# Two array copies of a two-layer graph kernel: from the start into the first edge loop

## What was changed

`ord16` and `ordE` are copied ahead of the first loop only up to row 5,792. The other 94,208 rows follow in 23 pieces of 4,096 rows, one at the head of each of the first 23 turns of eight steps, each piece as one transfer per array on SyncE's queue; a piece is issued after the one before it has landed. If the edges were unsorted, the pieces would go to an unused second half of the buffers. SyncE reads the 16 start positions of a turn into registers at once, where it read them one by one.

```diff
+COPIED = 23
+FIRST = E - COPIED * 4096
...
-        def turns(eng, k, body, after, midway=None):
+        def turns(eng, k, body, after, copy=None):
+            if copy:
+                copy(0)
             for u in range(UN):
                 body(u, u, 0)
-            if midway:
-                with eng.Fori(1, FIRST) as i:
+            if copy:
+                with eng.Fori(1, COPIED) as i:
+                    copy(i)
                     for u in range(UN):
                         body(i * UN + u, u, i)
-                midway()
-            with eng.Fori(FIRST if midway else 1, WHOLE[k]) as i:
+                eng.wait_ge(s_more, 16 * 2 * COPIED)
+            with eng.Fori(COPIED if copy else 1, WHOLE[k]) as i:
...
-            sp.dma_start(same(ord16[0:E, :], 1250), same(edge_attr_16, 1250)).then_inc(s_ident, 16)
+            sp.dma_start(same(ord16[0:FIRST, :], 1448), same(edge_attr_16[0:FIRST, :], 1448)).then_inc(s_ident, 16)
...
+            starts = [sp.alloc_register(f"start{n}") for n in range(16)]
             def load_rows(s, u, turn):
+                if u == 0:
+                    sp.load(starts, start_i[0][0:1, bass.ds(s * 2, 16)])
...
-                    at_ = bass.ds(piece(sp, 0, s, h), PIECE[0])
+                    at_ = bass.ds(sp.snap(starts[u * 2 + h], min_val=0, max_val=E), PIECE[0])
...
-            turns(sp, 0, load_rows, 0, lambda: sp.wait_ge(s_ident64[1], 16))
+            aside = sp.value_load(flag_i[0:1, 1:2], min_val=0, max_val=E + STEP)
+
+            def copy(i):
+                if not isinstance(i, int):
+                    sp.wait_ge(s_more, i * (16 * 2))
+                    sp.sem_inc(passed[0], 1)
+                r = i * 4096 + FIRST
+                for to, frm, n in ((ordE, edge_attr_64, 64), (ord16, edge_attr_16, 64)):
+                    sp.dma_start(to[bass.ds(r + aside, 4096), :].rearrange("(a r) w -> a (r w)", r=n),
+                                 frm[bass.ds(r, 4096), :].rearrange("(a r) w -> a (r w)", r=n)).then_inc(s_more, 16)
+            turns(sp, 0, load_rows, 0, copy)
...
-            pool.dma_start(same(ordE[0:first, :], 16, 1024), same(edge_attr_64[0:first, :], 16, 1024)).then_inc(s_ident64[0], 16)
-            pool.dma_start(same(ordE[first:E, :], 70, 1136), same(edge_attr_64[first:E, :], 70, 1136)).then_inc(s_ident64[1], 16)
+            pool.dma_start(same(ordE[0:FIRST, :], 16, 1448), same(edge_attr_64[0:FIRST, :], 16, 1448)).then_inc(s_ident64, 16)
...
+                    ts(flag_i[0:1, 1:2], banks[0:1, 0, 0, 430:431], 1.0, float(E + STEP), ALU.min, ALU.mult)
```

More of the change, by code:

```diff
@@ L67 @@
 HALF = 12
-FIRST = 5
+COPIED = 23
+FIRST = E - COPIED * 4096
 def gnn_kernel(nc, x, src, dst, edge_attr_16, edge_attr_3, edge_attr_4, edge_attr_64, node_vec1,
@@ L82, in gnn_kernel @@
         table = nc.dram_tensor("table0", (N, F), F32).ap()
-        ord16 = nc.dram_tensor("ord16", (E + STEP, 16), F32).ap()
+        ord16 = nc.dram_tensor("ord16", (2 * (E + STEP), 16), F32).ap()
         ordM = nc.dram_tensor("ordM", (E + STEP, META), F32).ap()
-        ordE = nc.dram_tensor("ordE", (E + STEP, 64), F32).ap()
+        ordE = nc.dram_tensor("ordE", (2 * (E + STEP), 64), F32).ap()
         keyD = nc.dram_tensor("keyD", (7 * TILE, TILE), BF16).ap()
@@ L140, in gnn_kernel @@
         accoff_i = [sb(f"accoff_i{k}", [1, NPIECE[k]], I32) for k in range(2)]
-        flag_i = sb("flag_i", [1, 1], I32)
+        flag_i = sb("flag_i", [1, 2], I32)
         pow2 = sb("pow2", [128, 8])
@@ L277, in gnn_kernel @@
         s_ident = sem("s_ident")
-        s_ident64 = [sem("s_ident640"), sem("s_ident641")]
+        s_ident64 = sem("s_ident64")
+        s_more = sem("s_more")
         s_un_in = sem("s_un_in")
@@ L468, in _ @@
             sp.wait_ge(s_ident, 16 * 9)
-            sp.wait_ge(s_ident64[0], 16)
+            sp.wait_ge(s_ident64, 16)
             sp.wait_ge(s_tabs, 1)
             sp.wait_ge(s_ordered, 1)
+            starts = [sp.alloc_register(f"start{n}") for n in range(16)]
             def load_rows(s, u, turn):
+                if u == 0:
+                    sp.load(starts, start_i[0][0:1, bass.ds(s * 2, 16)])
                 if not before(s, UN):
@@ L529, in same @@
                 return frm.rearrange("r w -> (r w)").rearrange("(a b w) -> b a w", a=a, w=w)
-            first = FIRST * UN * STEP
             pool.wait_ge(s_x, 32)
             pool.wait_ge(s_e4, 32)
-            pool.dma_start(same(ordE[0:first, :], 16, 1024), same(edge_attr_64[0:first, :], 16, 1024)).then_inc(s_ident64[0], 16)
-            pool.dma_start(same(ordE[first:E, :], 70, 1136), same(edge_attr_64[first:E, :], 70, 1136)).then_inc(s_ident64[1], 16)
+            pool.dma_start(same(ordE[0:FIRST, :], 16, 1448), same(edge_attr_64[0:FIRST, :], 16, 1448)).then_inc(s_ident64, 16)
             pool.wait_ge(s_flag, 1)
@@ L541, in _ @@
                 pool.wait_ge(s_ident, 16 * 9)
-                for n in range(2):
-                    pool.wait_ge(s_ident64[n], 16)
+                pool.wait_ge(s_ident64, 16)
                 d16 = edge_attr_16.rearrange("(p c) f -> p (c f)", p=EP)
```

## The computation

```python
edge_index = jnp.stack([src, dst])
# layer 0: w = MLP(edge_attr_16); message = w * table[src], coupled with edge_attr_4; segment mean over dst
x = _layernorm(x + _L0_gnn_ref(x, node_vec1, edge_attr_16, edge_attr_4, src, dst, ...), axis=-1)
# layer 1: w = MLP(edge_attr_64); message = w * x[dst], coupled with edge_attr_3; segment sum over src
x = _layernorm(x + _L1_gnn_ref(x, edge_attr_3, edge_attr_64, ..., edge_index), axis=-1)
```

## The kernel as it stood

| | |
|---|---|
| time, median of 3 runs | 3085.99 us (3084.46 to 3093.52) |
| profiled execution: its time / its span | 3100.35 us / 3098.7 us |
| PE busy | 2613.8 us (84%) |
| VectorE (DVE) busy | 2594.6 us (84%) |
| ScalarE (ACT) busy | 1715.2 us (55%) |
| GpSimd (POOL) busy | 1725.4 us (56%) |
| DMA, mean over the span | 113 GB/s |

### Its profile

One profiled execution on the slowest core, in us unless ns is written; L12 is line 12 of the kernel. 1 busy time (PEld: TensorE's weight loads), 2 busy tenths in 40 slices (PEclk: granted clock), 3 DMA queues, 4 the chain that ended last, 5 costly groups with the idle time before them and its releaser, 6 DMA issues. The chain is left out here.

```text
span 3098.7 us, 62924 instructions
## 1 busy us (share of the span) xinstructions
PE 2613.8 (84%) x11284; PEld 1569.2 (51%) x11284; DVE 2594.6 (84%) x6057; ACT 1715.2 (55%) x5224; POOL 1725.4 (56%) x1675
## 2 busy tenths in 40 slices
PE   3468888899889988897667776999999999999986
PEld 1234444455444444475666663444444444444446
DVE  6079999899999999646867746999999999999975
ACT  3423333333333333222343436888888888888854
POOL 0067777777777777401000007777777777777730
PEclk9999999999999999856899988999999999999995
DMA  9956666666665555601898983333333333333340
GB/s 245 318 97 98 101 99 98 97 97 98 97 97 99 98 99 96 58 0 49 222 241 226 246 240 90 88 88 88 88 88 88 88 88 88 88 88 88 86 38 26
DMA packets 628723, 349.73 MB, mean 113 GB/s; under 512 B 437795, under 2 KB 567490, under 8 KB 628281
## 3 DMA queue, kind: packets, MB, share of 16 engines
q0 software_dynamic: 85808, 191.51, 28.6%
q1 hardware_dynamic: 320800, 74.69, 14.0%
q10 hardware_dynamic: 222048, 82.76, 10.7%
HBM read 269.80 MB, written 138.18 MB: 132 GB/s over the span
## 5 line engine op out<-in xcount | busy, mean ns | idle before, releaser
L618 PE MATMUL pa<-msg,hot 128*125 128x449 f32 (+1 forms) x3328 | 1429.4, 573 | 173.0 <-DVE msg L1269 115.5
L575 POOL DMA_INDIRECT ring<-table,ring x832 | 855.0, 1028 | 385.8 <-issue 221.3
L618 PEld LDWEIGHTS pa<-msg,hot 128*125 128x125 f32 x3328 | 600.2, 190 | 821.1 <-issue 678.2
L903 ACT ACTIVATE gsh<-ring 128x160 f32<-128x160 f32 x832 | 287.7, 416 | 523.2 <-DMA ring<-table,ring 422.5
L605 POOL DMA_INDIRECT ring<-rows,idx x416 | 427.3, 1027 | 187.4 <-issue 187.4
L1199 DVE TENSOR_TENSOR acc<-acc,pa 125x449 f32 (+1 forms) x832 | 520.3, 625 | 8.3 <-PE pa L618 7.8
L605 POOL DMA_INDIRECT x_all<-rows,idx x416 | 427.9, 1029 | 126.8 <-issue 126.2
L618 PE MATMUL pw<-fc,hT 64*128 64x192 f32 (+1 forms) x3328 | 430.4, 357 | 0.0
L913 ACT ACTIVATE gsh<-x_all 128x160 f32<-128x160 f32 x1248 | 408.4, 420 | 0.1
L913 ACT ACTIVATE gsh<-ring 128x160 f32<-128x160 f32 x1248 | 408.3, 420 | 0.0
L618 PE MATMUL pw<-x_all,hot 125*128 x1664 | 285.0, 327 | 111.2 <-issue 49.4
(11 more groups left out here) (234 smaller groups left out, 3234.5 us busy)
## 6 DMA issues: line engine op xcount, KB each, us to landing
rows<-msg ACTq DMA_DIRECT2D x208, 320.0 KB, 5.3
keyb<-keyD SPq DMA_DIRECT2D x104, 256.0 KB, 4.6
ordE<-in_edge_attr POOLq DMA_DIRECT2D x1, 19880.0 KB, 120.7
rows<-ordE SPq DMA_DIRECT2D x208, 64.0 KB
rows<-ordE ACTq DMA_DIRECT2D x208, 64.0 KB
ring<-table,ring POOLq DMA_INDIRECT x832
ring<-ord SPq DMA_DIRECT2D x416, 16.0 KB
ring<-ordM SPq DMA_DIRECT2D x416, 10.0 KB
```

The lines of the kernel that those rows point to most:

```text
L575: pool.indirect_dma_start(gath[:, u % SL, t * F:(t + 1) * F], None, table, bass.IndirectOffsetOnAxis(ap=src_t, axis=0)).then_inc(gathered[ ...
L618: return nc.tensor.matmul(o, l, r, start=start, stop=stop)
L903: last = nc.scalar.activation(x_sh0[:, b2, t, :], gath[:, u2 % SL, t * F:(t + 1) * F], ACT.Copy, scale=rowsM[:, u2, t * META:t * META + 1])
```

## On the chip

Faster: a run takes 1.1% less time than it did.

The changed kernel took 3053.07 us (median of 4, 3048.72 to 3057.81) beside 3085.94 us before: a ratio of 0.9889 with a 95% interval of 0.9866 to 0.9912, some 33 us. The profiled execution took 3055.59 us, its span is 3053.9 us.

The account below looks back on a forecast made before the run. The prediction took the start to be bound by DMA and the loop to be paced by GpSimd's gathers. Its sum was 3086 - 45 (start) + 9 (pieces) = 3050 us, range 3036 to 3085.

Parts of the forecast that it names:

- That 85 us of waiting would give only some 43, because ScalarE's count becomes the last wait: Start: the loop can begin about 43 us earlier, not 85, since ScalarE's count, ending at 125.95 us, becomes the last wait.
- The forecast of 45 us: Start: whole gain ahead of the first loop, about 43 us from the earlier clear plus 2 us for a smoother first step.
- The 2 us added for a smoother first step: Start of the first loop: 2 us more gain, for a smoother first step.
- That the pieces fit into the loop at about 9 us, 0.4 us each: First loop: DMA share 0.64 leaves room for 90 us of copying; 23 pieces charged 0.4 us each, 9 us.
- The reason given: First loop: GpSimd sets the pace, 1.33 us per gather; four steps deep, it should mostly keep issuing when gathers land late.
- some 1060 us long: First loop: length assumed when finding room in the DMA engines for 90 us of copying.
- That gathers might stall behind the pieces and VectorE lose the full 3.9 us on each, 90 us in all: First loop, strongest way to slower: VectorE loses 3.9 us on each of 23 pieces, total about 3131 us; slower given 0.13.
- That SyncE's fewer reads lie off the path: First loop: SyncE's fewer register reads lie off the path; no time was counted for them.

Follow-up runs that it names:

- second pair of traces: Changed kernel and kernel before, files unchanged, run once more on one chip: 3051.98 us beside 3090.22 us, ratio 0.9881.
- the variants: Changed kernel with pieces left out, pieces twice, single reads, or start's copying put back: 3058.88, 3092.48, 3061.71, 3114.95 us, beside 3104.12 us for the kernel before.

## Review

### Why the prediction was right

The main cause is the start. Before the change, VectorE stood still for 85.67 us while 32 MB of edge arrays were copied from DRAM to DRAM, and cleared its accumulator only at 159.49 us; with 30.1 MB of the copying moved into the loop it cleared at 116.35 us, and the first message product came at 144.08 instead of 186.08 us, 42.0 us earlier (42.7 us in a second pair of traces). With the old copying put back into the start, beside everything else of the change, the first product was at 189.90 us and the kernel took 3114.95 us, where the kernel before took 3104.12 us on that chip: nothing was left of the gain. Both arrays were put back at once, so which of them holds the clear longer is not shown.

**That 85 us of waiting would give only some 43, because ScalarE's count becomes the last wait: right.** VectorE finished the clear at 126.41 us and then waited 3.60 us for the count, which ended at 129.91 us. The clear still waited 38.58 us, for the remaining transfers ahead of it, but that ran beside ScalarE's work. The forecast of 45 us took the count's end at 125.95 us over from the old trace; it came 4 us later, about as much as VectorE's wait for `edge_attr_3` near the beginning, ahead of anything that the change touches, was longer in this trace: 16.8 instead of 12.9 us (12.8 to 16.8 us over the eight traces). The 2 us added for a smoother first step came as 2.4: from the step that needs the count to the first product it took 14.07 us instead of 16.50, since that product waited 5.97 instead of 8.38 us for TensorE.

**That the pieces fit into the loop at about 9 us, 0.4 us each: right that they fit; that 9 us came near is in part luck.** The loop grew by 2.1 us in one pair of traces and by 7.9 us in the other. On a chip where both were run, it took 1109.15 us with the pieces left out and 1110.67 and 1111.28 us with them; a difference of 1.5 to 2.1 us is within the scatter of a loop, since that of the kernel before took 1113.58 us in one trace and 1107.63 in another. The reason given held: GpSimd sets the pace with gathers of 1.03 us and gaps of 0.3 us, and a gather that lands late is absorbed while GpSimd keeps issuing. After the change its longest wait was still 0.3 us, and its gaps were 250 us in all, as before. But the 0.4 us, for which the forecast had no working, was charged for late gathers, and the 7.9 us of the second pair lie elsewhere, in gather instructions of 1031 ns instead of 1021. Whether the pieces cause that stays open: on the chip where the pieces were also left out the instructions took 1026 ns without pieces, 1024 with them and 1022 with every piece copied twice. The forecast also took the loop to be some 1060 us long, where it was 1113.58; the sum does not use this.

**That gathers might stall behind the pieces and VectorE lose the full 3.9 us on each, 90 us in all: it did not happen, and the experiments show where the slack ends.** VectorE's wait for scaled gathers in the loop was 81.6 us before and 78.2 us after (75.6 and 86.5 us in the second pair). With every piece copied twice the loop took 1134.45 us, 23.2 us more than with single pieces on the same chip; ScalarE then waited up to 9.9 us for a gather and GpSimd up to 4.5 us for VectorE, and GpSimd's gaps grew from 250.2 to 271.9 us. So the slack is real, and it ends somewhere between one piece and two in a turn. My expectation that a second copy would fit as well, for 3 us, was wrong. The Trainium skill, "DMA: Bandwidth & Descriptors", section "Issuing engines are not separate DMA queues", says that transfers of all issuing engines run on the same 16 DMA engines and interleave. The trace agrees: doubling the pieces on SyncE's queue raised ScalarE's longest wait for a gather on GpSimd's queue from 7.0 to 9.9 us on one chip, although GpSimd waited for the row numbers of its gathers only 0.3 us in that loop and so issued them in time.

**That SyncE's fewer reads lie off the path: right.** With the positions read one by one the kernel took 3061.71 us beside 3104.12 us for the kernel before on that chip, and its loop 1111.28 us beside 1110.67 us with the wide read. It lies off the path by little, though: read one by one, SyncE waited only 4.5 us of that loop for a free row buffer, and 244.2 us with the wide read, so the wide read is what leaves it room.

The forecast was 3050 us; measured were 3053.07 us beside 3085.94 before and, in the repetition, 3051.98 us beside 3090.22. Its sum, 45 less and 9 more, was by the second pair 42.7 less and 7.9 more. What stays open is the stage between the loops: 558.6 to 565.7 us in the four traces of the kernels before and after, 569.4 to 581.7 us in the four of the variants, on another chip. It was shorter after the change in both pairs, by 5.4 and 3.2 us, and longest with the start's copying put back; whether a few microseconds of it belong to the change is not settled. It moves a single span by more than the pieces do, which is one reason why the difference of the first two traces, 44.8 us, is larger than that of the medians.

### What to carry to other kernels

When a transfer blocks a start, ask what would be the last wait without it, and count the gain only down to that: here 42 us of an 85 us wait, because another engine's work, which the loop needs too, ended only 33 us before the old gate opened. A bulk copy can be hidden in a loop whose DMA engines have room, if the delay that each piece brings to the loop's own transfers is absorbed before it reaches the engine that sets the pace, as 1.31 MB a turn was here and twice as much was not; try the copy at twice its size to see how far off that edge is. Look for the loop's pace in the engine that issues without waiting (here GpSimd, with gaps of 0.3 us throughout), not only in the one with the highest busy share.

### What was not expected

The cost of copying beside a loop is far from linear: on one chip the first 30 MB cost some 2 us of loop, no more than its scatter, and the second 23.2 us, as the DMA share of the loop went from 0.63 over 0.73 to 0.90 and the rate from 96 over 122 to 145 GB/s. The busy share of the DMA engines is also no measure of bytes: in the loop it rose only from 0.63 to 0.68 on the chip of the second pair of traces, with 97 and 122 GB/s moved, and the same 122 GB/s stood at a share of 0.73 on the other chip. And the mean length of GpSimd's gather instruction, 1021 to 1031 ns between traces, goes with up to 8 us of the loop (832 gathers), nearly as much as the pieces were charged for. And the wide read of the start positions, which gained nothing in time, left SyncE 244.2 us of waiting in the loop beside the pieces, where single reads left it 4.5 us.
